# Prologue of a gated recurrence: unit by mask and reciprocal alone, biases split on their own rows, and the state weights' low halves moved behind the input's products

### What is the reference?

```python
xT = jnp.swapaxes(x, 0, 1)                      # x: (8, 512, 256) f32, h0: (8, 256)
def step(h, x_t):
    fused = jax.nn.sigmoid(jnp.concatenate([x_t, h], axis=-1) @ w_W + w_b)
    hidden_state, output_state = jnp.split(fused, 2, axis=-1)
    memory_state = x_t @ wx_W + wx_b + hidden_state * (h @ wh_W + wh_b)
    h_new = output_state * h + (1.0 - output_state) * jnp.tanh(memory_state)
    return (h_new, h_new)
_, hs = jax.lax.scan(step, h0, xT)
return x + jnp.swapaxes(hs, 0, 1)
```

### What was edited?

The smallest values allowed for the two bounds are now added on TensorE into the same PSUM cells as the sums of magnitudes; VectorE masks the exponent straight from PSUM and takes the reciprocal, and its maximum and its multiplication go. The factor of 2 to the power of -13 stands in the matrix of ones. The bias is split by GpSimd with the upper halves of its words, row group by row group, and ScalarE multiplies these rows by the unit in place of the wider selecting tile. VectorE makes the input's parts and the last part of the input weights before the low halves of the state weights; the waits for those low halves stand now inside the first step of the loop. The streaming matmuls are redistributed, 4 and 10 before, 4, 6, 2, 2 and 2 after. ScalarE's order is changed: one high half, the input's copy, the bias rows, the other high half, the state's high half, the candidate's high halves.

```diff
-    LARGEST = 2.0 ** 13
-    PER_BOUND = 2.0 ** -8
+    PER_BOUND = 2.0 ** -13
...
+        LOW_GATES = KC
+        LOW_ALL = LOW_GATES + KC
...
@@ gpsimd
-            pool.wait_ge(consts_ready, PARTS + 1)
+            rows = [slice(32 * i, 32 * i + 32) for i in range(PARTS)]
+            pool.wait_ge(consts_ready, 3 + PARTS)
             pool.wait_ge(bias_in, 16)
-            nc.gpsimd.tensor_copy(bparts[:, 0, :], bias32[:, :]).then_inc(bias_steps, 1)
+            nc.gpsimd.tensor_tensor(bias_rest[:, :], bias32[:, :], upper(bias32[:, :]), ALU.subtract
+                                    ).then_inc(bias_steps, 1)
...
@@ scalar
+            act.dma_start(bias32[:, :], bias).then_inc(bias_in, 16)
             act.dma_start(h0_sb[:, :], h0.rearrange("p k b -> p (k b)")).then_inc(h0_in, 16)
-            act.dma_start(bias32[:, :], bias).then_inc(bias_in, 16)
...
+            act.wait_ge(scales_ready, 1)
+            high_half(0, 0)
+            act.wait_ge(scales_ready, 2)
+            act.wait_ge(x_first_in, 16)
+            copy_input(0)
+            act.wait_ge(bias_steps, 4)
+            nc.scalar.activation(brows_units[:, :], brows[:, :], ACT.Copy, scale=units[:, 0:1]).then_inc(brows_scaled, 1)
+            high_half(0, 1)
+            act.wait_ge(scales_ready, 3)
+            nc.scalar.activation(high(0), state(0), ACT.Copy).then_inc(high_ready, 1)
+            for kc in range(KC):
+                high_half(1, kc)
...
@@ vector
-            def take_unit(of, bounds_in, steps_before):
-
-                nc.vector.tensor_tensor(bounds[:, of], bounds_in, least[:, of], ALU.max).then_inc(unit_steps, 1)
...
-                nc.vector.tensor_scalar(shrink[:, of], powers[:, of].bitcast(fp32), 1.0 / (PER_BOUND * LARGEST), None,
-                                        ALU.mult).then_inc(unit_steps, 1)
...
-            dve.wait_ge(h0_in, 16)
-            top(TOP_H0, h0_sb[:, :], tops_ready)
             for kc in range(KC):
                 dve.wait_ge(state_weights_in[kc], 16)
                 top(TOP_WS[kc], ws32[:, kc, :], tops_ready)
+                if kc == 0:
+                    dve.wait_ge(h0_in, 16)
+                    top(TOP_H0, h0_sb[:, :], tops_ready)
+
             dve.wait_ge(bounded, 1)
+            nc.vector.tensor_scalar(powers[:, :], state_bounds.bitcast(int32), EXPONENT, None, ALU.bitwise_and
+                                    ).then_inc(unit_steps, 1)
+            dve.wait_ge(unit_steps, 1)
+            nc.vector.reciprocal(unit[:, :], shrink).then_inc(scales_ready, 1)
...
-            for i, (columns, ratio) in enumerate(RATIOS):
-                for kc in range(KC):
-                    dve.wait_ge(high_weights, KC * i + kc + 1)
-                    nc.vector.scalar_tensor_tensor(ws[:, 1, kc, columns], ws32[:, kc, columns], ratio,
-                                                   ws[:, 0, kc, columns], ALU.mult, ALU.subtract).then_inc(low_weights, 1)
             split_input(dve, nc.vector, 0)
             for kc in range(KC):
                 dve.wait_ge(input_rests, kc + 1)
@@ -387,6 +375,11 @@
                                         ).then_inc(input_rests, 1)
             dve.wait_ge(high_ready, 1)
             nc.vector.tensor_tensor(low(0), state(0), high(0), ALU.subtract).then_inc(low_ready, 1)
+            for i, (columns, ratio) in enumerate(RATIOS):
+                for kc in range(KC):
+                    dve.wait_ge(high_weights, KC * i + kc + 1)
+                    nc.vector.scalar_tensor_tensor(ws[:, 1, kc, columns], ws32[:, kc, columns], ratio,
+                                                   ws[:, 0, kc, columns], ALU.mult, ALU.subtract).then_inc(low_weights, 1)
...
@@ tensor
+            summed(state_bounds, least[:, :], True)
             stream_while(4)
+            pe.wait_ge(tops_ready, 2)
+            summed_tops(state_bounds, slice(0, 2))
             pe.wait_ge(tops_ready, KC + 1)
...
-            stream_while(10)
-            pe.wait_ge(consts_ready, CONSTS)
-            pe.wait_ge(pick_scaled, 1)
-            issue_all(bias_products(0, (HIDDEN, CANDIDATE, R, Z)))
-
+            summed_tops(state_bounds[:, 0:1], slice(2, 3)).then_inc(bounded, 1)
+            stream_while(6)
+
+            for kc in range(KC):
+                pe.wait_ge(input_weights_in[kc], 16)
             pe.wait_ge(input_copied[0], 1)
+            issue_all(first_products([(0, 0)]))
             pe.wait_ge(input_rests, KC)
-            issue_all(first_products([(0, 0), (1, 0)]))
-            pe.wait_ge(low_weights, KC * len(RATIOS))
+            issue_all(first_products([(1, 0)]))
+            pe.wait_ge(brows_scaled, 1)
+            issue_all(bias_products(0, (HIDDEN, CANDIDATE, R, Z), first=False))
+            stream_while(2)
             pe.wait_ge(input_split[0], 1)
             issue_all(first_products([(0, 1), (0, 2), (1, 1)]))
+            stream_while(2)
             pe.wait_ge(input_rests, 2 * KC)
             issue_all(first_products([(2, 0)], SUMS[:1])).then_inc(candidate_summed, 1)
             issue_all(first_products([(2, 0)], SUMS[1:]))
+            stream_while(2)
...
+                    if s == 0:
+
+                        pe.wait_ge(low_weights, LOW_GATES)
                     pe.wait_ge(high_ready, t + (s + 1))
                     state_products(R, 1, high)
                     state_products(R, 0, high)
                     if s == 0:
 
+                        pe.wait_ge(low_weights, LOW_ALL)
                         pe.wait_ge(candidate_copied, 1)
                     hidden_products(1, high)
```

More of the change, by code:

```diff
@@ L69, in gated_recurrence @@
         bias32 = sb("bias32", [P, P], fp32)
-        bparts = sb("bparts", [P, PARTS, P], bf16)
+        bias_rest = sb("bias_rest", [P, P], fp32)
         brows = sb("brows", [P, P], bf16)
+        brows_units = sb("brows_units", [P, P], bf16)
         pick = sb("pick", [P, BIASES * KC, GROUP * B], bf16)
-        pick_units = sb("pick_units", [P, BIASES * KC, GROUP * B], bf16)
         h0_sb = sb("h0_sb", [P, G], fp32)
@@ L89, in gated_recurrence @@
         ones = sb("ones", [P, P], bf16)
-        least = sb("least", [P, 2], fp32)
-        bounds = sb("bounds", [P, 2], fp32)
+        least = sb("least", [P, 2], bf16)
         powers = sb("powers", [P, 2], int32)
-        shrink = sb("shrink", [P, 2], fp32)
+        shrink = powers[:, :].bitcast(fp32)
         unit = sb("unit", [P, 2], fp32)
@@ L126, in gated_recurrence @@
         scales_ready = sem("scales_ready")
-        pick_scaled = sem("pick_scaled")
+        brows_scaled = sem("brows_scaled")
         high_weights = sem("high_weights")
@@ L146, in gated_recurrence @@
         y_out = sem("y_out")
-        CONSTS = 2 * PARTS + 1
+        LOW_GATES = KC
+        LOW_ALL = LOW_GATES + KC
         block = ctx.enter_context(nc.Block())
@@ L231, in _ @@
             for i, smallest in enumerate((2.0 ** -40, 1.0)):
-                nc.gpsimd.memset(least[:, i:i + 1], smallest * PER_BOUND).then_inc(first_consts, 1)
+                nc.gpsimd.memset(least[:, i:i + 1], smallest / P).then_inc(consts_ready, 1)
             nc.gpsimd.memset(brows[:, :], 0.0).then_inc(zeroed, 1)
@@ L236, in _ @@
             for i in range(PARTS):
-                pool.wait_ge(consts_ready, i + 1)
+                pool.wait_ge(consts_ready, 3 + i)
                 v = pick[32 * i:32 * i + 32, :, :]
@@ L241, in _ @@
                                         ).then_inc(consts_ready, 1)
-            pool.wait_ge(consts_ready, PARTS + 1)
+            rows = [slice(32 * i, 32 * i + 32) for i in range(PARTS)]
+            pool.wait_ge(consts_ready, 3 + PARTS)
             pool.wait_ge(bias_in, 16)
-            nc.gpsimd.tensor_copy(bparts[:, 0, :], bias32[:, :]).then_inc(bias_steps, 1)
+            nc.gpsimd.tensor_tensor(bias_rest[:, :], bias32[:, :], upper(bias32[:, :]), ALU.subtract
+                                    ).then_inc(bias_steps, 1)
             pool.wait_ge(bias_steps, 1)
-            nc.gpsimd.tensor_tensor(bias32[:, :], bias32[:, :], bparts[:, 0, :], ALU.subtract).then_inc(bias_steps, 1)
+            nc.gpsimd.tensor_copy(brows[rows[0], :], upper(bias32[rows[0], :])).then_inc(bias_steps, 1)
             pool.wait_ge(bias_steps, 2)
-            nc.gpsimd.tensor_copy(bparts[:, 1, :], bias32[:, :]).then_inc(bias_steps, 1)
+            nc.gpsimd.tensor_copy(brows[rows[1], :], upper(bias_rest[rows[1], :])).then_inc(bias_steps, 1)
             pool.wait_ge(bias_steps, 3)
-            nc.gpsimd.tensor_tensor(bparts[:, 2, :], bias32[:, :], bparts[:, 1, :], ALU.subtract).then_inc(bias_steps, 1)
+            nc.gpsimd.tensor_tensor(brows[rows[2], :], bias_rest[rows[2], :], upper(bias_rest[rows[2], :]), ALU.subtract
+                                    ).then_inc(bias_steps, 1)
             pool.wait_ge(bias_steps, 4)
[L253 to L258, removed]
             split_input(pool, nc.gpsimd, 1)
@@ L278, in turn_state, with high_half @@
```

(71 more changed lines are left out.)

### Where does the old version spend its time?

The page is one execution under the profiler, slowest core; times in us unless marked ns, Lnnn a source line. Parts: engine busy times, 40 slices in busy tenths (PEclk is TensorE's granted clock), DMA queues, the critical chain, the costliest instruction groups (busy, mean ns, idle before and its releaser), DMA issues.

```text
span 867.0 us, 56815 instructions
## 1 busy us (share of the span) xinstructions
PE 850.1 (98%) x24290; PEld 715.2 (82%) x24290; DVE 543.4 (63%) x2716; ACT 391.5 (45%) x1677; POOL 6.2 (1%) x22
## 2 busy tenths in 40 slices
PE   6999999999999999999999999999999999999998
PEld 4888888888888888888888888888888888888887
DVE  6666666666666666666666666666666666666665
ACT  3444444444444444444444444444444444444444
POOL 2000000000000000000000000000000000000000
PEclk9999999999999999999999999999999999999999
DMA  2000000000000000000000000000000000000000
GB/s 96 4 12 12 12 12 12 0 12 12 12 12 0 12 12 12 12 12 0 12 12 12 12 0 12 12 12 12 11 1 12 12 12 12 0 12 12 12 6 6
DMA packets 10232, 10.29 MB, mean 12 GB/s; under 512 B 1264, under 2 KB 9712, under 8 KB 10224
## 3 DMA queue, kind: packets, MB, share of 16 engines
q1 hardware_dynamic: 9936, 10.10, 3.6%
q10 hardware_dynamic: 288, 0.07, 0.0%
HBM read 5.97 MB, written 4.19 MB: 12 GB/s over the span
## 4 chain that ended last, share of the span: by engine, by line
PE 83%; DVE 9%; ACT 6%; issue 2%; DMA 0%; DVEq 0%
PE bank_r L549 25%; PE bank_c L556 15%; PE banks_mz L549 13%; PE banks_mz L490 11%; PE banks_mz L453 10%; PE bank_r L490 6%; DVE highs L404 4%; DVE banks_mz L399 4%; PE bank_c L490 3%; ACT reset_row L310 3%; ACT banks_mz L315 3%; DMA h_sb<-h 0%; DVE ws L381 0%; DVE tops L341 0%; DVE wi_last L386 0%
## 5 line engine op out<-in xcount | busy, mean ns | idle before, releaser
L278 ACT ACTIVATE carry<-carry,unit 128x16 f32<-128x16 f32 x513 | 163.0, 318 | 206.5 <-DVE carry L406 199.9
L549 PEld LDWEIGHTS bank_r<-highs,ws 128*128 128x128 f16 x4096 | 135.9, 96 | 138.7 <-DVE highs L404 138.7
L556 PE MATMUL bank_c<-highs,ws 128*128 128x8 f16 x4096 | 231.2, 169 | 0.0
L399 DVE TENSOR_TENSOR_SCAN banks_mz<-reset_row,bank_c 128x32 f32<-128x32 f32 x512 | 117.1, 229 | 172.2 <-ACT reset_row L310 172.2
L404 DVE TENSOR_TENSOR_SCAN highs<-banks_mz,carry 128x48 f16<-128x48 f32 x512 | 131.2, 256 | 126.9 <-ACT banks_mz L315 126.9
L453 PE MATMUL banks_mz<-ws 128*128 128x256 f16 x512 | 199.0, 389 | 0.0
L549 PE MATMUL bank_r<-highs,ws 128*128 128x32 f16 x4096 | 188.7, 181 | 7.5
L549 PE MATMUL banks_mz<-highs,ws 128*128 128x16 f16 x4096 | 179.9, 176 | 0.0
L556 PEld LDWEIGHTS bank_c<-highs,ws 128*128 128x128 f16 x4096 | 174.3, 96 | 0.0
L315 ACT ACTIVATE banks_mz<-banks_mz 128x32 f32<-128x32 f32 x512 | 93.2, 182 | 151.0 <-DVE banks_mz L399 151.0
L310 ACT ACTIVATE reset_row<-bank_r 128x16 f32<-128x16 f32 x512 | 95.3, 186 | 105.8 <-PE bank_r L549 105.8
(11 more groups left out here) (79 smaller groups left out, 1258.0 us busy)
## 6 DMA issues: line engine op xcount, KB each, us to landing
X<-x SPq DMA_DIRECT2D x33, 128.0 KB, 2.1
y<-X SPq DMA_DIRECT2D x32, 128.0 KB, 1.7
ws<-w_state SPq DMA_DIRECT2D x2, 384.0 KB, 3.7
wi<-w_input SPq DMA_DIRECT2D x2, 384.0 KB, 5.3
bias<-bias ACTq DMA_DIRECT2D x1, 64.0 KB, 4.2
h_sb<-h ACTq DMA_DIRECT2D x1, 8.0 KB, 3.6
```

The costliest lines, as they stand in the source:

```text
L278: return nc.scalar.activation(turned_state(q), state(q), ACT.Identity, scale=-1.0, bias=state_unit)
L399: nc.vector.tensor_tensor_scan(memory(par, sg), reset_row[:, :], memory_sums(par, sg), 0.0, ALU.mult, ALU.add).then_inc(gate_operands, 1)
L549: last = nc.tensor.matmul(to, weights(ws, part, kc, gate, o), moving, start=False, stop=True, skip_group_check=True)
L556: last = nc.tensor.matmul(hidden_sums(par, sg, o), weights(ws, part, kc, C, o), half_columns(half, q, kc), start=False, stop=True, skip_gr ...
```

### What were the times without the change?

| | |
|---|---|
| time, median of 3 runs | 869.21 us (868.9 to 869.96) |
| profiled execution: time | 868.88 us |
| profiled execution: span | 867.0 us |
| TensorE busy (PE) | 850.1 us, 98% of the span |
| VectorE busy (DVE) | 543.4 us, 63% |
| ScalarE busy (ACT) | 391.5 us, 45% |
| GpSimd busy (POOL) | 6.2 us, 1% |
| chain that ended last | PE 83%, DVE 9%, ACT 6%, issue 2% |
| granted TensorE clock, every slice | 9 tenths or more |

### Faster or slower?

New time over old: 0.9986, so close to no change.

The changed kernel takes 867.73 us (median of 22 executions, 867.51 to 867.98), the kernel before in the same rounds 868.92 us (868.61 to 869.96). The ratio is 0.9986, with a 95% interval of 0.9979 to 0.9992: 1.2 us less, inside the limit of 0.2%. The span of the profiled execution went from 867.0 to 865.9 us.

The account below looks back on a forecast made before the run. VectorE's prologue chain was taken to set when the loop's first step gets through. Hidden products starting at about 14.5 instead of 15.53, including 0.41 us from the unit, gave 869.21 - 1.0 = 868.2 us, range 867.6 to 869.0.

Parts of the forecast that it names:

- the low halves of the state weights going last on VectorE: VectorE's prologue: 2.29 us of halves stand last, input products run beside them; halves done near 14.4, hidden products about 14.5.
- The term of the unit: VectorE's chain from bounds to reciprocal: without maximum and multiplication, powers start at 6.64, not 6.84, reciprocal 0.21 earlier again; 0.41 us.
- otherwise the same: VectorE's prologue: apart from the 0.41 us saved, its total work stays unchanged, so the low halves end near 14.4.
- The bias copy on ScalarE: ScalarE's prologue: the narrower copy, in place of 0.71 us, is off the path; high halves are ready long before VectorE asks.
- The strongest counter-case, TensorE's lower clock: Loop entry: fewer, scattered streaming matmuls leave TensorE at its lower clock; first steps cost some 3 us more, about 871.2; slower 0.06.

Follow-up runs that it names:

- the unit's part alone: The kernel before with least values summed in PSUM, mask and reciprocal, no maximum or multiplication on VectorE, other order kept: 868.98 us against 869.04, ratio 0.9996.

### Why was the prediction right?

The main cause of the 1.2 us is that the first step of the loop gets through 1.06 us sooner: its hidden products (the matmuls of the state with the candidate's weights) start at 14.47 us instead of 15.53, and from there to VectorE's last instruction both kernels take 849.09 us. Everything else is at the edges.

The forecast time, 868.2 us, stood 0.47 above the measured 867.73. Of this, 0.29 is its starting point: 869.21 was the median of three executions, and 22 gave 868.92. The forecast gain of 1.0 us compares with 1.19.

**The step that carries most of it, the low halves of the state weights going last on VectorE, was forecast rightly.** TensorE no longer issues 12 input products behind VectorE's last instruction, and only what needs the low halves waits for them. The forecast put VectorE's end at about 14.4 and the hidden products at 14.5; they were at 14.42 and 14.47. The chain that ended last in the changed kernel names TensorE's streams ahead of the loop, which end at 14.26, but they don't hold the entry: with streams of 2 columns in place of 384 the time was the same, 867.72 us, and TensorE waited 0.34 us for the low halves. With this order alone and TensorE kept at work ahead of the bias products, the hidden products started at 14.82, 0.71 us earlier than before, and the time was 868.05 us against 869.15. From VectorE's input rests (the input weights less their upper halves) to the hidden products, it is 15.53 - 8.19 = 7.34 us before, 14.82 - 8.13 = 6.69 with the order alone and 14.47 - 7.79 = 6.68 in the changed kernel, so this step gives about 0.66 of the 1.06 us.

**The term of the unit was forecast as 0.41 us, and its total came out through two errors that cancel, which is luck.** The forecast removed the maximum and the multiplication and had the masking start at 6.64, with its old length. In fact the masking took 0.16 us where it had taken 0.34, so the reciprocal followed 0.19 us behind it and not 0.37. Against that, the masking started at 6.87: the initial state is now transferred behind the biases, landed at about 5.5, and VectorE stood 0.36 us for it. The forecast did not speak of this swap at all. The net gain in front of the input rests was 8.19 - 7.79 = 0.40 us, and 0.40 + 0.66 = 1.06. With the unit's part alone in the kernel before, the hidden products started at 14.93, 0.60 us earlier, of which 0.11 were loads that landed earlier; with the two transfers put back in their old order in the changed kernel, they started at 14.22 and the time fell to 867.42 us.

The traces do not put the shorter masking down to reading PSUM. In the kernel before it ran beside a subtraction of GpSimd on the biases, and the multiplication behind it, of the same 128x2 cells and from SBUF, took 0.17 us once that was over:
```profile
6.73 0.43 POOL L251 TENSOR_TENSOR bparts<-bias,bparts 128x128 bf16<-128x128 f32 x1
6.84 0.34 DVE L348 TENSOR_SCALAR powers<-bounds 128x2 int32<-128x2 int32 x1
...
7.21 0.17 DVE L351 TENSOR_SCALAR shrink<-powers 128x2 f32<-128x2 f32 x1
```

In the changed kernel GpSimd is done with the biases at 6.08, as they are loaded first and split in fewer instructions. So the swap of the two transfers works both ways. It makes VectorE wait for the state, and it keeps GpSimd's subtraction off VectorE's chain. With the old order put back the masking started 0.41 us earlier, but a product behind it took 0.36 us instead of 0.14 beside that subtraction, and the entry gained only 0.25. The new way to split the biases was not run by itself.

**VectorE's total was not quite "otherwise the same".** Its state's low part took 0.37 us instead of 0.17, and the first two low halves 1.54 instead of 1.41, both while GpSimd splits the second half of the input. Before, the same work of GpSimd ran beside VectorE's later low halves and its first input part, which took 1.05 and 0.48 us and now take 0.87 and 0.28. The two sums, 3.11 us before and 3.06 after, are nearly equal, so the end stood where it was forecast. The Trainium skill says in "GPSIMD Engine Reference", Specifications, that GpSimd shares its SBUF interfaces with VectorE, with contention where VectorE has two SBUF inputs; these instructions have them, and the lengths agree with it. No run here moved GpSimd's work alone.

**The bias copy on ScalarE was rightly called off the path**: all high halves are ready at 9.61 + 0.89 = 10.50, and VectorE asks for the first at 12.08.

**The strongest counter-case, TensorE's lower clock, was real, but not where it was put.** It was forecast for the first steps of a changed kernel with fewer streams, priced at some 3 us for which it gave no row. The streams are not fewer: 4 + 10 = 14 before, 4 + 6 + 2 + 2 + 2 = 16 after. The changed kernel runs its input products at the lower clock until about 11.2 and at the upper from 11.60 (four products of 64 columns in 0.21 and then 0.12 us), and has no upper group of times: 22 executions lie within 0.47 us. The kernel before is the one with a pause of TensorE, from 6.39 + 3.36 = 9.75 to 10.79, as its timeline shows:
```profile
6.39 3.36 PE L506 MATMUL banks_mz<-pick,ones 128*128 128x384 bf16 x10
...
10.79 0.44 PE L490 MATMUL bank_c<-pick_units,brows 128*128 128x64 bf16 x6 [1.04 <-ACT pick_units L290]
```

With only VectorE's order changed and that pause left in, one execution stayed at the lower clock until 14.66 and brought the hidden products at 16.14, and 6 of 10 spans were 0.7 to 1.4 us above the rest. With the pause filled by streams of the same count, all 11 spans lay within 0.3 us. With the unit's part alone, where the pause is 0.68 us, 4 of 10 spans were 1.0 us or more above the rest. The kernel before has upper spans as well, 868.0 to 869.0 in 7 of 31 executions; they were not traced, so that the pause makes them is likely but not shown. What is left of the medians' difference beside the entry, 1.19 - 1.06 = 0.13 us, was not traced either. It fits the kernel before being late in some executions, and the lowest times, 868.61 and 867.51, differ by 1.10. The profile's granted clock reads 1.00 throughout the prologue of both kernels and shows none of this; only the lengths of equal matmuls do. The Trainium skill says in "TensorE: Matmul & The Clock Gate", What's actually happening, that the number of matmuls at the lower clock varies between runs of one kernel. The two groups of spans fit that, but one execution of each kernel was traced.

### What carries over to other kernels?

When an engine's prologue is one unbroken chain, order it by who waits: what another engine needs in order to do more work goes first, and what is needed only at the last moment goes last; here that was worth about 0.66 us with no work removed. Count the transfers that start a chain as part of it, since moving one behind another cost 0.25 us, and look at what GpSimd does beside a short chain of VectorE. If executions of a kernel fall into two groups, look at both ends: a pause of TensorE ahead of its first dense stretch, with the lengths of equal matmuls compared instead of the granted clock, and the landing of the last store.

### What did the runs show of the hardware that was not expected?

- **The end of the program depends on the count of instructions.** Taking six matmuls out ahead of the loop put a transfer of instructions beside the last store in the profiled execution, which then landed in 3.4 us instead of 1.7, and 7 of 10 spans were 867.1 us or more, against 866.2 at most in the changed kernel; as many matmuls of 2 columns in the same places brought 1.7 us and 867.72 us back, against 869.07. That the transfer delays the store was seen together with it, not forced.
- **Some time lies outside the span.** It is 1.7 to 2.1 us in nearly all executions, but 2.3 to 2.8 us in 7 of 31 of the kernel before, 2.8 to 3.0 us in 3 of 21 in later rounds, and 2.6 us in 4 of 10 with the unit's part alone. In the changed kernel it is 1.7 to 1.8 us in all 22. The trace of the kernel before has a transfer of instructions just behind its last instruction, and that of the changed kernel has none. That execution had 1.9 us outside its span, with the transfer about 0.9 us behind its end; the traced one with the unit's part alone had 2.6 us, with the transfer about 1.7 us behind. Whether the one comes from the other is open. Together with 4 spans of 867.4 to 868.0, against 866.2 to 866.4 in the other six, it is why the median with the unit's part alone did not fall with its entry.
- **Four short VectorE instructions that ran beside a subtraction of two tensors on GpSimd ended just behind it.** The masking in the kernel before ended at 7.18 us and GpSimd's subtraction at 7.16; with VectorE's order alone changed, 7.25 and 7.23; a product of one column with the two transfers in their old order, 7.09 and 7.07; the low part of the state in the changed kernel, 12.15 and 12.13. Their lengths were 0.34, 0.41, 0.36 and 0.37 us, against 0.14 to 0.17 for the same instructions, or one of the same shape, without a subtraction beside them.
